# A two-layer expert block and a mixing layer: the transposes of the sums from TensorE to VectorE and DMA

## The diff under test

VectorE transposes every group's sum in squares of 32x32 into `turned`, and sixteen DMAs within SBUF bring each quarter of the partitions to its place, in `rows` or `last_sums`. This replaces the transposes and copies through PSUM. There is one buffer `turned`, so a turn waits until the DMAs of the turn before have landed, and the sync engine issues turns and stores in a fixed order. The mixing of the third group is moved behind the last second-layer products, and its sum on VectorE behind the last group's low parts. The columns of three groups of the output come in another order, and the host puts them back.

```diff
+SQ = 32
+QUARTERS = P // SQ
+TURNS = [(0, 6), (1, 7), (3, 9), (2, 10)]
+TURN_OF_PART, TURN_OF_LAST = {0: 0, 1: 1, 2: 3}, 2
+TURN_DMAS = QUARTERS * QUARTERS
...
+            def move_squares(m):
+                to = last_sums if m == TURN_OF_LAST else rows
+                sp.wait_ge(squares_turned, DC * (m + 1))
+                for of in range(QUARTERS):
+                    for at in range(QUARTERS):
+                        sp.dma_start(to[SQ * at:SQ * (at + 1), of], turned[SQ * of:SQ * (of + 1), at]).then_inc(turn_landed, 16)
...
+            move_squares(0)
+            store_part(0)
+            move_squares(1)
+            store_part(1)
+            move_squares(2)
+            move_squares(3)
+            store_part(2)
...
-            def copy_rows(k):
...
-                    nc.scalar.activation(rows_hi[:, c, to], t_all(k, c), ACT.Copy).then_inc(rows_hi_ready, 1)
...
-                    nc.scalar.activation(rows[:, c, to], t_all(k, c), ACT.Copy).then_inc(rows_copied, 1)
+            def high_rows(k):
+                act.wait_ge(turn_landed, 16 * TURN_DMAS * (TURN_OF_PART[k] + 1))
                 for c in range(IC):
+                    nc.scalar.activation(quarters(rows_hi, c), by_quarter(rows, c), ACT.Copy).then_inc(rows_hi_ready, 1)
...
-                     (8, 5): [(copy_rows, 0)], (9, 5): [(copy_rows, 1)], (11, 1): [(keep_last_sums, 0)], (11, 5): [(copy_rows, 2)]}
+                     (7, 7): [(high_rows, 0)], (10, 0): [(high_rows, 1)], (11, 7): [(high_rows, 2)]}
...
+            def turn_squares(m, c):
+                grp, t = TURNS[m]
+                dve.wait_ge(acc_ready, DC * t + c + 1)
+                if m > 0:
+                    dve.wait_ge(turn_landed, 16 * TURN_DMAS * m)
+                v.transpose(turned[:].rearrange("p m (i r c b) -> p c r i m b", i=IC, r=RH, c=DC)[:, c],
+                            acc[:, grp, c].rearrange("p (r i m a) -> p r i m a", r=RH, i=IC, m=QUARTERS)).then_inc(squares_turned, 1)
...
-                     (8, 5): [(low_rows, 0)], (9, 0): [(add_rows, 0)], (9, 5): [(low_rows, 1)], (10, 0): [(add_rows, 1)],
-                     (11, 5): [(low_rows, 2)], (11, 7): [(add_rows, 2)]}
+                     (7, 4): [(turn_squares, 0, 0), (turn_squares, 0, 1)], (8, 0): [(low_rows, 0)], (8, 6): [(add_rows, 0)],
+                     (9, 1): [(turn_squares, 1, 0)], (9, 4): [(turn_squares, 1, 1)], (10, 1): [(low_rows, 1)],
+                     (10, 4): [(turn_squares, 2, 0)], (10, 5): [(turn_squares, 2, 1)], (10, 7): [(add_rows, 1)],
+                     (11, 3): [(turn_squares, 3, 0)], (11, 4): [(turn_squares, 3, 1)]}
...
-            dve.wait_ge(y_ready, DC * len(PARTS))
+            low_rows(2)
+            dve.wait_ge(turn_landed, 16 * TURN_DMAS * len(TURNS))
             for r in range(RH):
...
+            add_rows(2)
             for r, c in LAST:
...
-            def turn(k):
...
-            def turn_last(_):
...
-                     (8, 6): [(turn, 0)], (9, 1): [(conv, 0)], (9, 6): [(turn, 1)], (10, 1): [(conv, 1)],
-                     (11, 1): [(turn_last, 0)], (11, 5): [(turn, 2)]}
+                     (8, 5): [(conv, 0)], (10, 6): [(conv, 1)]}
...
+            N_LAST = HC * len(STEPS) - 1
+            for r in range(RH):
+                for n in range(N_LAST - LAG, N_LAST):
+                    second_last(n, r)
+            for r in range(RH):
+                second_last(N_LAST, r)
             conv(2)
-            for r in range(RH):
-                for n in range(HC * len(STEPS) - 1 - LAG, HC * len(STEPS)):
-                    second_last(n, r)
             for r in range(RH):
                 mix_last(r)
```

More of the change, by code:

```diff
@@ L55 @@
 PARTS = [(0, 0, RH, 6), (0, RH, RH, 7), (1, 0, RH, 10)]
+SQ = 32
[3 more added lines that the diff above has]
+TURN_DMAS = QUARTERS * QUARTERS
+RUN = IC * HALF // QUARTERS
 LAST = [(r, oc) for r in range(RH) for oc in range(DC)]
@@ L146, in build @@
         norm = sb("norm", [P, B * DC])
-        rows = sb("rows", [P, IC, HALF])
-        last_sums = sb("last_sums", [P, RH, IC, D])
+        rows = sb("rows", [P, QUARTERS, RUN])
+        last_sums = sb("last_sums", [P, QUARTERS, RUN])
+        turned = sb("turned", [P, QUARTERS, RUN])
         rows_hi = sb("rows_hi", [P, IC, HALF], F32R)
@@ L204, in build @@
         acc_ready = sem("acc_ready")
-        rows_in_psum = sem("rows_in_psum")
+        squares_turned = sem("squares_turned")
+        turn_landed = sem("turn_landed")
         rows_hi_ready = sem("rows_hi_ready")
         rows_ready = sem("rows_ready")
-        rows_copied = sem("rows_copied")
         conv_ready = sem("conv_ready")
@@ L211, in build @@
         h_scaled = sem("h_scaled")
-        last_turned = sem("last_turned")
-        last_sums_ready = sem("last_sums_ready")
         last_rows_ready = [sem(f"last_rows_ready{r}") for r in range(RH)]
@@ L221, in build @@
         block = ctx.enter_context(nc.Block())
-        BANKS_READ_AT = {0: 7, 1: 8, 2: 10}
+        BANKS_READ_AT = {0: 7, 1: 9, 2: 10}
         HIGH_FROM = {1: 2 * HC + 6, 2: 4 * HC, 3: 6 * HC, 4: 8 * HC}
@@ L232, in t_bank, with by_quarter, quarters @@
         def t_bank(k, ic):
-            return {0: mlp[1], 1: mlp[0], 2: mlp[0]}[k][ic]
-        def t_all(k, ic):
-            return t_bank(k, ic)[:, 0:PARTS[k][2] * D]
+            return {0: mlp[1], 1: mlp[1], 2: mlp[0]}[k][ic]
+        def by_quarter(k_rows, ic):
+            return k_rows.rearrange("p q (i f) -> p q i f", i=IC)[:, :, ic]
+        def quarters(tile, ic):
+            return tile[:, ic].rearrange("p (q f) -> p q f", q=QUARTERS)
         def last_rows(r, ic):
@@ L242, in last_conv @@
         def last_conv(r, oc):
-            return (hid if r == 0 else mlp[0])[oc][:, 0:D]
+            return (hid if r == 0 else mlp[1])[oc][:, 0:D]
+        last_hi, last_lo = x_hi[:, 0], x_lo[:, 0]
+        last_sum = turned[:].rearrange("p q f -> p (q f)").rearrange("p (i n) -> p i n", i=IC)
         def hid_bank(n):
@@ L250, in last_cols @@
             return slice(r * D, (r + 1) * D)
-        def in_rows(r, rs):
-            return slice(r % RH * D, (r % RH + rs) * D)
         def cols(tile, g, c, r, rs, i0, i1):
@@ L304, in _, with store_part @@
                 sp.dma_start(w2_raw[:], w2e[bass.ds(e, 1)].rearrange("e p j d -> p (e j) d")).then_inc(w2_landed, 16)
-            for k, (b, r, rs, _) in enumerate(PARTS):
+            def move_squares(m):
[4 more added lines that the diff above has]
+                        sp.dma_start(to[SQ * at:SQ * (at + 1), of], turned[SQ * of:SQ * (of + 1), at]).then_inc(turn_landed, 16)
+            def store_part(k):
+                b, r, rs, _ = PARTS[k]
                 for oc in range(DC):
                     sp.wait_ge(y_ready, DC * k + oc + 1)
-                    sp.dma_start(out[b, oc, :, r * D:(r + rs) * D],
-                                 acc[:, 2 * b + r // RH, oc, in_rows(r, rs)]).then_inc(stored, 16)
+                    sp.dma_start(out[b, oc, :, r * D:(r + rs) * D], acc[:, 2 * b + r // RH, oc]).then_inc(stored, 16)
+            move_squares(0)
[5 more added lines that the diff above has]
+            store_part(2)
             for m, (r, oc) in enumerate(LAST_BY_SP):
@@ L431, in high_w2 @@
                 nc.scalar.activation(w2_hi[:, 0, a:z], w2_raw[:, a:z], ACT.Copy).then_inc(sw2_hi_ready[k], 1)
-            def copy_rows(k):
-                _, r, rs, _ = PARTS[k]
-                to = in_rows(r, rs)
+            def high_rows(k):
+                act.wait_ge(turn_landed, 16 * TURN_DMAS * (TURN_OF_PART[k] + 1))
                 for c in range(IC):
-                    act.wait_ge(rows_in_psum, IC * k + c + 1)
-                    nc.scalar.activation(rows_hi[:, c, to], t_all(k, c), ACT.Copy).then_inc(rows_hi_ready, 1)
-                for c in range(IC):
-                    act.wait_ge(rows_ready, IC * k + c + 1)
-                    nc.scalar.activation(rows[:, c, to], t_all(k, c), ACT.Copy).then_inc(rows_copied, 1)
+                    nc.scalar.activation(quarters(rows_hi, c), by_quarter(rows, c), ACT.Copy).then_inc(rows_hi_ready, 1)
             def add_biases(b, j):
@@ L469, in high_weights @@
                 last.then_inc(w_hi_ready, 1)
-            def keep_last_sums(_):
-                for r in range(RH):
-                    for c in range(IC):
-                        act.wait_ge(last_turned, IC * r + c + 1)
-                        nc.scalar.activation(last_sums[:, r, c], last_rows(r, c), ACT.Copy).then_inc(last_sums_ready, 1)
             def scale_high(n):
@@ L520, in _ @@
                     act.wait_ge(last_rows_added, IC * r + c + 1)
-                    nc.scalar.activation(rows_hi[:, c, last_cols(r)], rows[:, c, last_cols(r)], ACT.Copy).then_inc(last_hi_ready, 1)
+                    nc.scalar.activation(last_hi[:, c, last_cols(r)], last_sum[:, c, last_cols(r)], ACT.Copy).then_inc(last_hi_ready, 1)
             act.wait_ge(y_ready, DC * (len(PARTS) + RH))
@@ L597, in sum_norm @@
```

(55 more changed lines are left out.)

## What the kernel has to compute

```python
for e in range(E):
    h = gelu(context_c @ ew1[e] + eb1[e])
    y = h @ ew2[e] + eb2[e]
    out = out + w_be[:, e][:, None, None] * mask[e][None, :, None] * y
shared = gelu(context_c @ sw1 + sb1) @ sw2 + sb2
x = x + (out + shared)
# second layer, on the result x of the first
w = scale * weight[:, :, :, 0] * cond[:, None, :]
w = w * rsqrt(sum(w * w, axis=2, keepdims=True) + 1e-08)
x = x + einsum('boi,bil->bol', w, x.reshape(b, 256, 1024)).reshape(b, 1024, 256)
```

## Baseline

| | |
|---|---|
| median of 3 runs | 276.61 us (276.21 to 277.21) |
| profiled execution | 277.21 us |
| its span | 275.4 us |
| TensorE matmul busy | 270.1 us (98%), 1324 instructions |
| VectorE busy | 180.4 us (66%), 381 instructions |
| ScalarE busy | 118.6 us (43%), 221 instructions |
| DMA | 15.97 MB, 5503 packets |

### Profiler output for the unedited kernel

How to read it: one execution, slowest core, us unless ns; L and a number is a source line. 1 busy time by engine, 2 the same in 40 slices (tenths; PEclk the granted TensorE clock), 3 DMA queues, 4 the chain that set the end, 5 groups by cost and what they waited for, 6 DMA issues and landing times.

```text
span 275.4 us, 3870 instructions
## 1 busy us (share of the span) xinstructions
PE 270.1 (98%) x1324; PEld 230.6 (84%) x1324; DVE 180.4 (66%) x381; ACT 118.6 (43%) x221; POOL 21.8 (8%) x63
## 2 busy tenths in 40 slices
PE   7899999999999999999999999999999999999995
PEld 7688888788788888888888888889999888888895
DVE  3695879463698389857468656459888655337374
ACT  3754242222555555353534422256625232475831
POOL 2400000258700000000100000000000000000000
PEclk9999999999999999999999999999999999999999
DMA  6940000004413402240000340000020020000022
GB/s 177 381 171 2 0 1 0 2 0 136 172 14 140 155 0 56 102 155 0 2 2 14 142 155 2 4 2 2 2 79 2 0 79 2 2 0 4 4 76 76
DMA packets 5503, 15.97 MB, mean 58 GB/s; under 512 B 1248, under 2 KB 2016, under 8 KB 4448
## 3 DMA queue, kind: packets, MB, share of 16 engines
q1 hardware_dynamic: 5184, 15.26, 15.6%
q10 hardware_dynamic: 288, 0.26, 0.3%
HBM read 13.42 MB, written 2.10 MB: 56 GB/s over the span
## 4 chain that ended last, share of the span: by engine, by line
PE 95%; DMA 2%; DVE 1%; SPq 0%; ACT 0%; issue 0%; DVEq 0%
PE mlp L750 16%; PE hid L750 16%; PE mlp L752 16%; PE mlp L751 16%; PE hid L751 15%; PE hid L752 15%; DMA w_raw<-in_w1s_dram 2%; PE mlp L786 1%; SPq L270 0%; DVE w_lo L645 0%; ACT w_hi L426 0%; DVE acc L739 0%; PE mlp L797 0%; DVE rows_lo L735 0%; PE hid L797 0%
## 5 line engine op out<-in xcount | busy, mean ns | idle before, releaser
L506 ACT ACTIVATE gelu<-hid,b 128x512 f32<-128x512 f32 x64 | 44.0, 689 | 90.1 <-PE hid L752 90.1
L714 DVE CAST h_hi<-gelu 128x512 fp32r<-128x512 f32 x88 | 37.5, 426 | 64.2 <-ACT gelu L506 63.8
L750 PE MATMUL hid<-x_hi,w_hi 128*128 128x512 f32 (+1 forms) x190 | 72.5, 382 | 0.8 <-DVE w_lo L645 0.8
L751 PE MATMUL hid<-x_lo,w_hi 128*128 128x512 f32 (+1 forms) x190 | 71.9, 378 | 0.0
L752 PE MATMUL hid<-x_hi,w_lo 128*128 128x512 f32 (+1 forms) x190 | 71.8, 378 | 0.0
L752 PE MATMUL mlp<-h_hi,w_lo 128*128 128x512 f32 (+1 forms) x176 | 66.3, 377 | 0.0
L750 PE MATMUL mlp<-h_hi,w_hi 128*128 128x512 f32 (+1 forms) x176 | 66.3, 377 | 0.0
L751 PE MATMUL mlp<-h_lo,w_hi 128*128 128x512 f32 (+1 forms) x176 | 66.3, 377 | 0.0
L716 DVE TENSOR_TENSOR h_lo<-gelu,h_hi 128x512 fp32r<-128x512 f32 x88 | 61.6, 700 | 3.0
L750 PEld LDWEIGHTS hid<-x_hi,w_hi 128*128 128x128 f32 x190 | 35.7, 188 | 7.5 <-DVE w_lo L645 1.2
L752 PEld LDWEIGHTS hid<-x_hi,w_lo 128*128 128x128 f32 x190 | 35.7, 188 | 6.2
(11 more groups left out here) (141 smaller groups left out, 203.8 us busy)
## 6 DMA issues: line engine op xcount, KB each, us to landing
w_raw<-in_w1e_dram SPq DMA_DIRECT2D x4, 1024.0 KB, 4.8
w_raw<-in_w2e_dram SPq DMA_DIRECT2D x4, 1024.0 KB, 4.9
acc<-in_xt_dram SPq DMA_DIRECT2D x3, 512.0 KB, 8.4
out_dram<-acc SPq DMA_DIRECT2D x6, 256.0 KB, 2.1
w_raw<-in_w1s_dram SPq DMA_DIRECT2D x3, 256.0 KB, 6.3
w_raw<-in_w2s_dram SPq DMA_DIRECT2D x1, 768.0 KB, 7.9
acc<-in_xt_dram SPq DMA_DIRECT2D x2, 256.0 KB, 3.3
out_dram<-acc SPq DMA_DIRECT2D x3, 128.0 KB, 2.0
```

What stands on the lines that cost most here:

```text
L506: nc.scalar.activation(gelu[:, n % G_RING], hid_bank(n)[:], ACT.Gelu_apprx_tanh, bias=by).then_inc(gelu_ready, 1)
L714: v.tensor_copy(h_hi[:, n % H_RING], gelu[:, n % G_RING]).then_inc(h_hi_ready, 1)
L750: nc.tensor.matmul(to, s_hi, m_hi, start=first, stop=False)
L751: nc.tensor.matmul(to, s_hi, m_lo, start=False, stop=False)
```

## Forecast, written ahead of the run

TensorE, with 95% of the chain that ended last, was taken to bound the kernel. Best case 276.6 - 4.2 - 0.3 = 272.1 us; with 1.0 us charged for the tail, likeliest 273.1 us, range 271.6 to 275.2.

## On the chip

Run time went up by 5.4%.

The changed kernel takes 292.04 us (median of 6 runs, 290.18 to 292.47), the kernel before 276.49 us: a ratio of 1.0536, with a 95% interval of 1.0513 to 1.0558. It is 15.6 us slower.

A forecast was written before the change was run, and what follows sets the result against it.

The forecast's parts named there:

- What the change removes: TensorE's queue loses four sets of eight transposes, 1.06 us each, 4.2 us together; 0.3 us more is covered at the end.
- the wait at the end: First product of TensorE's last mixing waits for the low part; the third group's mixing put there can cover 0.3 us.
- What a turn takes: Sixteen small DMAs a turn, priced from stores at 0.43 us an issue and 2.0 us landing: about 9 us.
- The forecast's own figure for being slower: A turn takes 14 us or more, the tail waits some 5 us, ScalarE stalls: about 279 us; chance of slower 0.09.
- Whether the wait has room: First three turns have about 9 us before ScalarE or VectorE needs them; second layer's three-block lag absorbs a short delay.
- The tail: Fourth turn, issued some 4.5 us before the last first-layer product ends, gives its low part about 1 us late: 1.0 us.
- VectorE's load: VectorE gets eight transposes of 128x512, 0.7 us each, 5.6 us in all, placed where it has slack.

## Review

### Why the prediction was wrong

The main cause: a turn (here the sixteen small DMAs that bring one group's transposed sum to its partitions) is issued by one engine, one DMA after the other, and takes 11 to 14 us, of which the issues alone take 10.0 to 12.4 us; ScalarE waits for a turn three times (8.0, 7.9 and 6.6 us) with the next gelu, or the last group's high parts, behind the wait, and TensorE runs dry. With four DMAs a turn and the same bytes, but without the move between quarters of the partitions, the kernel took 273.27 us; with the same sixteen DMAs issued by two engines, 273.70 us; the change as it was took 292.04 us.

- **What the change removes** (forecast 4.2 us for the four sets of transposes, and 0.3 us at the end). The direction was right, the first size too large: the sets were worth 3.3 us. The forecast took the 1.06 us that a set is busy, but products after it overlap its end: around the set at 252.71 us the starts go from 252.47 to 253.53 us, 0.94 us more than the usual 0.12, and each of the other three sets delays the starts by 0.79 us. With two issuers, where a wait of 0.35 us is left, TensorE starts its last first-layer product at 257.47 us and before at 260.40 us (a gelu ahead of all turns starts at 160.77 and 160.68 us): 3.0 us earlier, about the 3.3 us less that wait (0.5 us from start to start). TensorE's last product starts at 268.99 in place of 272.31 us, 3.4 us earlier when the 0.1 us at the beginning is counted, so the wait at the end was worth about 0.4 us.
- **What a turn takes** (forecast about 9 us: sixteen issues of 0.43 us, and a landing of 2.0 us). This step failed. The landing was right (1.9 us), but 0.43 us was read from three stores to DRAM, and these issues came 0.63 to 0.78 us apart on average. The first turn took 13.7 us from its first issue to its first use. The forecast's own figure for being slower was 14 us a turn; it was held unlikely on a price from another kind of DMA.
- **Whether the wait has room** (forecast: the first three turns have about 9 us before they are needed, and the three blocks by which the second layer runs behind absorb a short delay). This failed too. The change had itself moved ScalarE's high part of the first group six blocks ahead, from block 5 of step 8 to block 7 of step 7. ScalarE's last gelu ahead of the wait ended at 177.0 us, 5.7 us after the first issue at 171.34 us. The 8.0 us of waiting were more than the stock: TensorE stood 2.7 us, VectorE came out with a backlog, and TensorE stood 2.8 us more at the first group's mixing, whose PSUM bank VectorE had not yet read. With only the first turn's users put back to their places of before, the kernel took 281.77 us.
- **The tail**, the wait for the fourth turn at the third group's mixing (forecast 1.0 us). It lost 4.3 us, and 1.3 us more because the third group's mixing ran in part at half clock after the stop. Each part of the order makes the next late: the third turn's squares were ready at 242.4 us, but the sync engine, in order, first stored a sum that came at 248.2 to 249.6 us, and issued the turn at 250.03 us; VectorE then waited 2.1 us for it to land before it could overwrite the one buffer; so the fourth turn began at 265.62 us, 2.9 us before the last first-layer product ended, where 4.5 us were forecast.
- **The sum.** Five stops of 12.8 us and 4.2 us of half clock, less the 3.7 us gained (3.3 and 0.4), make 13.3 us. The spans differ by 288.5 - 275.4 = 13.1 us, and the changed one was 0.7 us ahead before the first turn: 13.8 us. About 0.5 us of it stays open, and so do the 2.5 us by which the medians differ more than the two traced executions.
- **VectorE's load** was rightly held harmless: eight transposes of about 0.7 us are in every changed kernel here, also in the two of 273 us. That these two came close to the forecast of 273.1 us is in part luck: each gained 3.4 us where 4.5 us were forecast, and had no tail where 1.0 us was.

### What to carry to other kernels

Price a group of small DMAs by the number of issues on one engine, with the distance of issues of the same kind (here within SBUF), and ask how long the group takes from its first issue to its last landing. Then find the point where each in-order engine reaches the wait, and what stands behind it: here a gelu did, and 8 us of waiting on an engine that was 40% busy stopped TensorE. Here fewer issues or a second issuer brought back all of it (273.27 and 273.70 us), and a later first wait two thirds (281.77 us).

### What the runs showed that was not expected

- The issue of a DMA within SBUF took 0.59 us in the median and came every 0.63 us, with 32 partitions as with 128 (0.61 us); weight loads of 1 MB were issued in 0.33 us, and in the same kernel the stores to DRAM in 0.34 us in the median. The Trainium skill, page "DMA: Bandwidth & Descriptors", section "Issuing engines are not separate DMA queues", says that starting DMAs on several engines saves only the sequencer's time, which is usually small beside the DMA itself. The first half agrees: with a second issuer a turn fell from 13.7 to 7.0 us. The second does not hold here: sixteen issues took 10 us or more, one landing 1.9 us, and the measurement decides.
- GpSimd issued a small DMA every 0.49 to 0.53 us (eight in 3.91 to 4.27 us), no slower than the sync engine, whose issues came every 0.62 to 0.78 us beside it, as they did alone.
- A stop of 2.5 us (ahead of 188.17 us) was followed by half clock, one of 1.8 us (ahead of 233.94 us) was not, with a grant of 1.00 from 231 to 241 us. The runs of the changed kernel near 292 us have a mean grant of 0.976 to 0.977, the two near 290 us 0.982 and 0.988.
- Why an issue within SBUF takes longer than one from or to DRAM is not shown.
